# A Householder tridiagonalization step with its arithmetic divided anew between ScalarE, VectorE and TensorE

## The diff under test

ScalarE takes over tau, the scaled mask (`minv`), `zx`, `Au` and `p`; the square root reads its operand straight from PSUM, where a matmul of its own (64 columns, bank 0) puts the squared norm ahead of the dots (now bank 6). The scalars are derived from the raw root `2*|x|` and its reciprocal. The operand row is 64 wide (`PC`) instead of 128. The filler matmuls that stood behind the sums now stand behind the matmul that waits for p, in other numbers. The reflectors are stored into V once for each block.

```diff
-        XC, EC, PC = 126, 127, 128
+        XC, EC, PC = 62, 63, 64
...
+        WARM_EARLY, WARM_LATE = (2, 4), (2, 3)
...
-            dots = banks[0][:, :, :]
+            n2 = banks[0][:, 0, XC:EC]
+            dots = banks[6][:, :, :]
...
                                 pe.wait_ge(h_p, k)
                                 heads = tiles if j == PANEL - 1 else tiles[0:1]
                                 for t in heads:
-                                    mm(dots[:, 1, P - w:P], R[:, t, EC:PC].broadcast_to([P, P]), R[:, t, PC:PC + w],
+                                    mm(dots[:, 1, PC - w:PC], R[:, t, EC:PC].broadcast_to([P, P]), R[:, t, PC:PC + w],
                                        start=(t == heads[0]), stop=(t == heads[-1]))
+                                keep_warm(WARM_LATE[lone])
 
                             pe.wait_ge(h_x, k + 1)
                             for t in tiles:
-                                last = mm(dots[:, 0, 0:P], R[:, t, XC:EC].broadcast_to([P, P]), R[:, t, w:PC + w],
+                                last = mm(banks[0][:, 0, 0:PC], R[:, t, XC:EC].broadcast_to([P, P]), R[:, t, 0:PC],
+                                          start=(t == tiles[0]), stop=(t == tiles[-1]))
+                            last.then_inc(h_n2, 1)
+                            for t in tiles:
+                                last = mm(dots[:, 0, 0:PC], R[:, t, XC:EC].broadcast_to([P, P]), R[:, t, w:PC + w],
                                           start=(t == tiles[0]), stop=(t == tiles[-1]))
                             last.then_inc(h_D, 1)
...
-                            keep_warm(3 if lone else 1)
+                            keep_warm(WARM_EARLY[lone])
...
                             last.then_inc(h_g, 1)
-                            keep_warm(2)
 
                         done = blk * PANEL + first + len(steps_of(first, blk))
                         rows = 2 * len(steps_of(first, blk))
+                        keep_warm(1)
                         pe.wait_ge(h_p, done)
-                        pe.wait_ge(h_w, done)
-                        pe.wait_ge(h_pe, 2 * done)
                         for t in tiles:
                             nc.tensor.transpose(pPd[0:rows, 0, t * P:(t + 1) * P], R[:, t, PC:PC + rows], ident1)
+                        pe.wait_ge(h_w, done)
+                        pe.wait_ge(h_pe, done)
...
 (ScalarE)
                             act.wait_ge(h_n2, k + 1)
-                            A_(nrm[:, :], n2, ACT.Sqrt).then_inc(h_nrm, 1)
-
+                            A_(nrm2[:, :], n2, ACT.Sqrt, scale=4.0).then_inc(h_root, 1)
+                            act.wait_ge(h_sgn, k + 1)
+                            A_(unity[:, :], sgn[:, :], ACT.Copy, scale=2.0).then_inc(h_s1, 1)
+                            act.wait_ge(h_root, k + 1)
+                            A_(nrmh[:, :], nrm2[:, :], ACT.Copy, scale=0.25).then_inc(h_half, 1)
+
+                            act.wait_ge(h_inv, k + 1)
+                            A_(minv[:, here].unsqueeze(2), later[:, here, slice(k + 1, k + 2)], ACT.Copy, scale=inv).then_inc(h_m, 1)
+                            act.wait_ge(h_mag, k + 1)
+                            act.wait_ge(h_s1, k + 1)
+                            A_(tau, mag[:, :], ACT.Copy, scale=unity[:, :]).then_inc(h_tau, 1)
+                            act.wait_ge(h_m, k + 1)
+                            act.wait_ge(h_r, k + 1)
+                            for t in tiles:
+                                last = A_(zx[:, t:t + 1], zr[:, t, 0:1], ACT.Identity, scale=minv[:, t:t + 1],
+                                          bias=lift[:, t, slice(k + 2, k + 3)])
+                            last.then_inc(h_zx, 1)
                             act.wait_ge(h_u, k + 1)
                             A_(Pe[:, here, w:w + 1], u_col, ACT.Copy).then_inc(h_pe, 1)
+                            act.wait_ge(h_tau, k + 1)
+                            for t in tiles:
+                                last = A_(Au[:, t:t + 1], zr[:, t, 1:2], ACT.Identity, scale=tau, bias=zr[:, t, 0:1])
+                            last.then_inc(h_Au, 1)
                             act.wait_ge(h_z, k + 1)
-                            A_(R[:, here, EC:PC], unit[:, here, slice(k + 2, k + 2 + 1)], ACT.Copy).then_inc(h_e, 1)
-                            A_(V[:, here, slice(k, k + 1)], u_col, ACT.Copy).then_inc(h_pe, 1)
...
+                            A_(R[:, here, EC:PC], unit[:, here, slice(k + 2, k + 3)], ACT.Copy).then_inc(h_e, 1)
+                            act.wait_ge(h_Au, k + 1)
+                            act.wait_ge(h_beta, k + 1)
+                            A_(p_col, Au[:, here].unsqueeze(2), ACT.Copy, scale=nbeta).then_inc(h_p, 1)
...
 (VectorE; the lines after the change)
+                            dve.wait_ge(h_D, k + 1)
+                            v.tensor_scalar(sgn[:, :], x0, 0.0, 0.5, ALU.is_ge, ALU.subtract).then_inc(h_sgn, 1)
+                            if j:
...
+                                i_E = ch.mark(v.tensor_tensor(Ec[:, here, :, 0:w], Pe[:, here, 0:w].unsqueeze(2).broadcast_to([P, nt, 2, w]),
+                                                              dots[:, 0:2, PC - w:PC].unsqueeze(1).broadcast_to([P, nt, 2, w]), ALU.mult))
...
+                            v.reciprocal(inv, nrm2[:, :]).then_inc(h_inv, 1)
+                            i_ax = ch.mark(scaled(nax[:, :], x0, -2.0, sgn[:, :], ALU.mult, ALU.mult))
+                            if j:
+                                ch.reach(i_E)
+                                i_C = ch.mark(v.tensor_reduce(Cc[:, here, :], Ec[:, here, :, 0:w], AX.X, ALU.add))
...
+                            i_es = ch.mark(v.tensor_scalar(es[:, here], e, unity[:, :], None, ALU.mult))
...
+                            scaled(mag[:, :], n2, inv, nrmh[:, :]).then_inc(h_mag, 1)
                             if lone:
                                 take_zr().then_inc(h_r, 1)
...
+                            scaled(u, es[:, here], mag[:, :], x).then_inc(h_u, 1)
...
+                            i_om = ch.mark(scaled(om[:, :], nax[:, :], mag[:, :], mag[:, :], ALU.subtract, ALU.mult))
                             if not lone:
                                 take_zr().then_inc(h_r, 1)
+                            ch.reach(i_om)
+                            v.reciprocal(nbeta, om[:, :]).then_inc(h_beta, 1)
...
+                            i_uA = ch.mark(scaled(uA[:, here], u, nbeta, minv[:, here], ALU.mult, ALU.mult))
...
+                                scaled(x, uA[:, here], xa, zx[:, here]).then_inc(h_x, 1)
```

More of the change, by code:

```diff
@@ L241, in build @@
         uA = sb("uA", [P, T2])
-        zs = sb("zs", [P, T2])
         zx = sb("zx", [P, T2])
-        nx = sb("nx", [P, 2])
-        n2, x0 = nx[:, 0:1], nx[:, 1:2]
-        kept = sb("kept", [P, N, 2])
+        es = sb("es", [P, T2])
+        minv = sb("minv", [P, T2])
+        lift = sb("lift", [P, T2, N + PAD])
+        kept = sb("kept", [P, N, 3])
         square = sb("square", [P, N])
         flip = sb("flip", [P, N])
-        nrm, sgn, n2s, nrms, inv, om2, rtau, bR, ua, k2 = (sb(n, [P, 1]) for n in
-            ("nrm", "sgn", "n2s", "nrms", "inv", "om2", "rtau", "bR", "ua", "k2"))
+        om_row = sb("om_row", [P, N])
+        nrm2, nrmh, sgn, unity, nax, mag, om, ua, k2 = (sb(n, [P, 1]) for n in
+            ("nrm2", "nrmh", "sgn", "unity", "nax", "mag", "om", "ua", "k2"))
         PHASES = ((0, (0, 1)), (P, (1,)))
@@ L253, in build @@
         LAST = N - 1
+        WARM_EARLY, WARM_LATE = (2, 4), (2, 3)
         with nc.Block() as block:
-            h_x, h_e, h_D, h_n2, h_z, h_nrm, h_u, h_r, h_g, h_p, h_pe, h_w, h_T, h_Tc, h_dl, h_A, h_step, h_end = (
-                sem(n) for n in ("x_ready", "unit_ready", "dots_ready", "norm2_ready", "Ax_ready", "norm_ready", "u_ready", "zr_ready", "sums_ready",
-                "p_ready", "u_kept", "w_ready", "panel_turned", "panel_copied", "update_ready", "A_updated", "step_dve", "end_dve"))
-            dots = banks[0][:, :, :]
+            (h_x, h_e, h_n2, h_D, h_z, h_root, h_half, h_sgn, h_s1, h_inv, h_mag, h_tau, h_m, h_zx, h_beta, h_u, h_r, h_Au, h_g, h_p, h_pe, h_w,
+             h_T, h_Tc, h_dl, h_A, h_V, h_step, h_end) = (sem(n) for n in (
+                "x_ready", "unit_ready", "norm2_ready", "dots_ready", "Ax_ready", "root_ready", "half_ready", "sign_ready", "unit_sign_ready", "inverse_ready",
+                "magnitude_ready", "tau_ready", "mask_scaled", "z_scaled", "beta_ready", "u_ready", "zr_ready", "Au_ready", "sums_ready",
+                "p_ready", "u_kept", "w_ready", "panel_turned", "panel_copied", "update_ready", "A_updated", "V_kept",
+                "step_dve", "end_dve"))
+            n2 = banks[0][:, 0, XC:EC]
+            dots = banks[6][:, :, :]
             pZ = banks[1]
@@ L332, in _ @@
                 A_(R[:, :, EC:PC], unit[:, :, 1:2], ACT.Copy).then_inc(h_e, 1)
+                A_(lift[:, :, :], unit[:, :, :], ACT.Copy, scale=LIFT).then_inc(h_V, 1)
```

(72 more changed lines are left out.)

## What the kernel has to compute

```python
def _L1_gnn_ref(features, A, W1, b1, W2, b2):
    deg = jnp.sum(A, axis=0) + jnp.sum(A, axis=1) - jnp.diagonal(A)
    d_inv_sqrt = jnp.where(deg > 0, jax.lax.rsqrt(deg), 0.0)
    L = jnp.diag(deg) - A
    L_norm = d_inv_sqrt[:, None] * L * d_inv_sqrt[None, :]
    _, U = jnp.linalg.eigh(L_norm)
    agg = jnp.einsum('mn,bnd->bmd', U.T, features)
    h = jax.nn.relu(agg @ W1 + b1)
    out = h @ W2 + b2
    return jnp.einsum('nm,bmd->bnd', U, out)
...
    x = _layernorm(x + _L0_gnn_ref(x, adj, L0_gnn_Wqkv, L0_gnn_Wo), axis=-1)
    x = _layernorm(x + _L1_gnn_ref(x, adj, L1_gnn_W1, L1_gnn_b1, L1_gnn_W2, L1_gnn_b2), axis=-1)
    x = _layernorm(x + _L2_gnn_ref(x, adj, L2_gnn_W, L2_gnn_b_lin, L2_gnn_b), axis=-1)
    x = _layernorm(x + _L3_gnn_ref(x, adj, ...), axis=-1)
```

## Where the time went without the edit

| what | value |
|---|---|
| median of 3 runs | 2785.13 us (2779.74 to 2790.08) |
| the profiled execution, and its span | 2779.71 us, 2778.0 us |
| first and last step (L383, start) | 24.8 us, 1013.8 us |
| 40 to 300 us (phase one), granted TensorE clock | 1.00 |
| 760 to 960 us (phase two), granted TensorE clock | 0.90 |
| 760 to 960 us, busy: PE, DVE, ACT | 150.31, 174.14, 31.85 us |
| ScalarE's copy of u (L344), mean of 255 | 205 ns |
| TensorE's sums, 2 columns (L307), mean | 258 ns |
| TensorE's dots, 128 columns (L291), mean | 314 ns |

### Its profile

One profiled execution on the slowest core, in us unless ns is written; L12 is line 12 of the kernel. 1 busy time (PEld: TensorE's weight loads), 2 busy tenths in 40 slices (PEclk: granted clock), 3 DMA queues, 4 the chain that ended last, 5 costly groups with the idle time before them and its releaser, 6 DMA issues. The chain is left out here.

```text
span 2778.0 us, 40864 instructions
## 1 busy us (share of the span) xinstructions
PE 1777.5 (64%) x10702; PEld 1528.8 (55%) x10702; DVE 2056.6 (74%) x11488; ACT 698.2 (25%) x2432; POOL 255.7 (9%) x367
## 2 busy tenths in 40 slices
PE   6777787777777750000000504868998998999987
PEld 5777777666666640000000403657776877877776
DVE  6888888888888889998889996755535446355364
ACT  1111111111111121000000102544443443544434
POOL 0000000000000004232223200210001001010010
PEclk9999999999998875555555657889999999999999
DMA  0000000000000010000000000110000000000000
GB/s 27 1 1 1 1 1 1 2 1 1 1 1 1 1 35 17 0 0 1 1 1 0 1 1 23 53 46 8 16 0 15 15 0 15 0 15 15 0 8 8
DMA packets 23031, 23.33 MB, mean 8 GB/s; under 512 B 1585, under 2 KB 19665, under 8 KB 22737
## 3 DMA queue, kind: packets, MB, share of 16 engines
q1 hardware_dynamic: 20304, 13.15, 1.6%
q0 software_dynamic: 2560, 8.39, 0.9%
HBM read 13.15 MB, written 8.39 MB: 8 GB/s over the span
## 5 line engine op out<-in xcount | busy, mean ns | idle before, releaser
L272 PE MATMUL bank<-const 128*128 128x128 f32 x2134 | 373.3, 302 | 0.0
L272 PEld LDWEIGHTS bank<-const 128*128 128x128 f32 x2134 | 306.5, 208 | 0.3
L668 DVE SCALAR_TENSOR_TENSOR q<-rec,nb,q 128x14 f32<-128x14 f32 (+1 forms) x1270 | 276.4, 257 | 0.0
L664 DVE RECIPROCAL rec<-q 128x14 f32<-128x14 f32 (+1 forms) x1270 | 247.9, 237 | 13.3 <-DVE q L668 3.4
L1411 ACT ACTIVATE gate<-bank,gbias 128x128 f32<-128x128 f32 (+3 forms) x576 | 208.7, 433 | 180.7 <-PE bank L1366 134.0
L307 PE MATMUL bank<-zr,R 128*128 128x2 f32 x766 | 126.3, 258 | 179.6 <-DVE zr L401 98.4
L775 PE MATMUL bank<-tq,const 128*128 128x1 f32 x2 | 0.6, 364 | 368.0 <-DVEq L855 368.0
L307 PEld LDWEIGHTS bank<-zr,R 128*128 128x128 f32 x766 | 108.8, 195 | 222.6 <-DVE R L380 220.9
L775 PEld LDWEIGHTS bank<-tq,const 128*128 128x128 f32 x2 | 0.5, 314 | 368.1 <-DVEq L855 368.1
L299 PE MATMUL bank<-R,A 128*128 128x128 f32 x1278 | 192.5, 283 | 1.2 <-DVE A L449 0.4
L341 ACT ACTIVATE nrm<-nx 128x1 f32<-128x1 f32 x255 | 51.8, 203 | 526.4 <-DVE nx L383 526.4
(11 more groups left out here) (359 smaller groups left out, 4290.5 us busy)
## 6 DMA issues: line engine op xcount, KB each, us to landing
xnext<-in_x SPq DMA_DIRECT2D x16, 256.0 KB, 3.3
x_scratch<-x1out POOLq DMA_DIRECT2D x16, 256.0 KB, 3.7
xin<-x_scratch SPq DMA_DIRECT2D x16, 256.0 KB, 2.8
out<-yout POOLq DMA_DIRECT2D x16, 256.0 KB, 2.7
const<-in_consts SPq DMA_DIRECT2D x1, 1495.5 KB, 6.2
adjN<-in_adj SPq DMA_DIRECT2D x1, 256.0 KB, 6.5
wqkv<-in_L_gnn_Wqkv SPq DMA_DIRECT2D x1, 192.0 KB, 7.6
W<-in_L_gnn_W SPq DMA_DIRECT2D x2, 64.0 KB, 3.6
```

Source lines behind the costliest of these rows:

```text
L272: mm(banks[7][:, 0, 0:P], ones, ident1, start=True, stop=True)
L664: inverse.append(ch.mark(v.reciprocal(rec[:, side, 0:points], q[:, row_of(side, i - 1), 0:points])))
L668: done[side] = ch.mark(v.scalar_tensor_tensor(q[:, r, 0:points], rec[:, side, 0:points], nb2[:, max(r, r + side):max(r, r + side) + 1], q[ ...
```

## Expected

The prediction took latency round the ring, with no engine full, as the bound. Phase one +54, phase two -21, block ends -10 and final row arithmetic +1 gave +24 us, shaded to +17: 2802 us, range 2725 to 2850.

## Measured

The kernel now needs 15.6% more time.

The kernel after takes 3223.62 us (median of 4, 3219.11 to 3227.26) against 2787.61 us before on the same chip: a ratio of 1.1563, 95% interval 1.1524 to 1.1601. It is 436 us slower.

What follows compares the result with a forecast made beforehand.

Steps and rivals of the forecast that it cites:

- 64 columns recover perhaps 0.05 us a step: Phase one, start of the dots: the narrower operands win back about 0.05 of the 0.45 us that the norm matmul adds.
- the prediction's first premise: Where the change acts, no engine is full; latency round the ring bounds steps of 3.82 and 3.54 us.
- Two zx, a copy, two Au and p on ScalarE take about as long as the 1.06 us from zr to p's end on VectorE: Phase one: ScalarE's chain takes about 1.06 us, estimated from its 0.2 us copies, so p ends at about 3.45 us as before.
- p at 2.35 us in phase two: Phase two: p ends at 2.35 us instead of 3.18, giving a 3.35 us step and -21 us over 112 steps.
- The 10 us less at the block ends: Phase two, block ends: transposes wait less, which saves some 10 us.
- The filler cannot start before p exists: Behind p's matmul: TensorE runs in order, so filler adds 0.45 us to a phase-one step, 0.67 to a phase-two step.
- zr stands where it stood, 2.39 us after the start: Phase one: the lighter VectorE queue returns about 0.4 us, offsetting the later dots, so zr stays at 2.39 us.
- The strongest way to faster: ScalarE delivers p early, filler hides in the wait for x; steps of 2.7 and 3.7 us, about 2680 us; faster: 0.33.

## Looking back

### Why the prediction was wrong

The prediction was 2802 us, slower with a chance of 0.50; the kernel took 3223.6 us. The direction held, the size did not.

**The main cause.** The prediction took TensorE's pace from the kernel before, and with operands of 64 columns TensorE lost its higher clock in phase one, the first 128 steps. That phase grew from 534.4 to 942.3 us; the whole loss is 436 us. Three parts of the change, undone one after the other, gave back: operands of 128 columns instead of 64, 185.7 us (3223.6 to 3037.9); the vectors Au and p computed on VectorE instead of ScalarE, 192.3 us (to 2845.6); the filler matmuls back from behind the matmul that waits for p to behind the sums, 134.2 us (to 2711.3). With all three undone the kernel is 72.7 us faster than the one before the change, so nothing else in the change is a loss on balance. Phase one ended at 764.9, 595.2 and 541.0 us as they were undone, so of its growth some 177 us go with the width, 170 with p on ScalarE and 54 with the filler. These shares depend on the order, since the clock links the parts: put alone into the kernel before, 64 columns cost 227.0 us.

**64 columns recover perhaps 0.05 us a step: the step that failed worst.** It looked at the width as a duration only and put the clock at nothing, without a reason. With 64 columns TensorE stayed at 1.2 GHz from its first step on, nearly all through phase one: four filler loads spanned 0.97 us instead of 0.53, and a step took 7.01 us instead of 3.82. The only two steps in which it ran at 2.4 GHz took 5.02 and 5.01 us, which prices the clock at 2.0 us in a step. With that the prediction's first premise fell too, that no engine is full and only latency counts: at the lower clock TensorE's weight loads were busy 238 of 260 us, and the six loads that the change added to a step (30 instead of 24) take some 1.3 us there, an estimate at 0.215 us each, from eight loads in 1.83 us and four in 0.97. That the width brought the clock down in phase one is shown from both sides: put alone into the kernel before, it brought TensorE down to 0.50 of full speed, and taken out of the kernel after, it brought the filler loads back to 0.53 us. What it is in the narrower operands that does this stays open; in phase two the kernel after held 2.4 GHz with them most of the time (granted 1.00 from 1000 to 1050 us). The Trainium skill, page TensorE: Matmul & The Clock Gate, section What's actually happening, says that the throttled state is the default and that activity releases it. The traces agree with the first: both kernels start with 0.97 us for four loads, and the kernel before leaves that in its second step. The second they bear out only in part: in the kernel after the weight loads were hardly ever idle, and TensorE stayed at the lower level.

**Two zx, a copy, two Au and p on ScalarE take about as long as the 1.06 us from zr to p's end on VectorE: mis-sized.** (zr is VectorE's read of A times x, with its corrections; zx, Au and p are made from it.) They took 1.90 us in phase one, with one more copy that the prediction left out, of the next unit column. The estimate came from a copy of 0.2 us, whose scale is a constant. An operation with one operand per partition took 0.30 us (p, 296 ns; tau, 294 ns), with two 0.37 us (zx 377 ns, Au 372 ns), and the two Au of a step 0.65 us together. The Trainium skill, page ScalarE: Activation LUTs, section What ACT_TABLE_LOAD costs, states 186 ns for an operation with constants and about 93 ns more for each such pointer operand; the traces agree to within 20 ns, at 171 to 203, 294 to 296 and 372 to 377 ns. With Au and p back on VectorE, p ended 0.79 us after zr started.

**p at 2.35 us in phase two: mis-sized, and mostly not by ScalarE's price.** p ended 2.83 us after the step's start, so that a step took 3.83 us instead of 3.35, and the gain forecast there became a loss of some 28 us. With Au and p back on VectorE the step was only 0.18 us shorter (3.89 to 3.71 us), so most of the miss lies in the estimate of 2.35 itself, which no row of the kernel before carried. The 10 us less at the block ends held: with 128 columns in the kernel after, the seven such steps of phase two took 35.5 us together, before the change 45.3.

**The filler cannot start before p exists: right, and its size too.** The prediction put 0.45 us into 120 steps and 0.67 us into 112, 129 us in all. Without that filler the kernel with 128 columns was 136.2 us faster, and a phase-two step 0.67 us shorter. It is this term that put the forecast on the slower side. Two sums beside it are slightly off, 3.45 + 0.37 + 0.45 being 4.27 us and 2.35 + 0.36 + 0.67 being 3.38; that is worth some 3 us.

**zr stands where it stood, 2.39 us after the start: right at the higher clock only.** With 128 columns and p on VectorE, TensorE at 2.4 GHz, zr started 2.38 us after the norm matmul's loads (386.33 to 388.71). At the lower clock it was 3.76 us (391.86 to 395.62), and zr waited for TensorE's A times x.

**The strongest way to faster**, filler hidden in the wait for x, did not happen: x, the next column, was done 1.4 us before the next norm matmul's loads in phase one (397.45 to 398.86) and 1.0 us in phase two (1045.60 to 1046.59). With the filler behind the sums and p on VectorE, a phase-two step did fall to 3.04 us, toward the 2.7 us named there.

### What to carry to other kernels

Narrowing a matmul's moving operand is not free where its weight load sets the pace: here it saved 0.06 us of a phase-two step, and TensorE can lose its higher clock by it, as it did in phase one. Compare the span of one unchanged instruction (here the filler's loads) before and after, rather than the recorded clock or the busy share. Filler belongs where TensorE waits for something that is still being made, not behind the last operand's arrival; and a chain of one-column operations costs more on ScalarE for every operand that it takes per partition (here some 0.09 us each).

### What the runs showed of the hardware that was not expected

- A TensorE that is hardly ever idle can stay at 1.2 GHz: with 64-column operands in the kernel before, its weight loads were busy for 96.97 of 100 us at a granted clock of 0.50. The kernel after, with the same columns, had them busy for 36.26 of 50 us in phase two at 1.00.
- In these traces the recorded clock is 1.00 from the start until the first recorded event (at 716 us in the kernel after), also where TensorE runs at the lower level: four loads spanned 0.97 us under a recorded 1.00, and 88 matmuls in 20 us under 0.50 are the same pace.
- ScalarE takes 171 to 203, 294 to 296 and 372 to 377 ns for an operation of one or two columns with none, one and two operands per partition.
